# A graph attention layer: the first adjacency unit in sixteen transfers, and the start-up work dealt out anew

### What is the reference?

```
h  = relu(layernorm(x))
Wh = h @ W                                  # 8192 x 128
s1, s2 = Wh @ a[:128], Wh @ a[128:]
e  = leaky_relu(s1[:, None] + s2[None, :], 0.2)
attention = softmax(where(adj > 0, e, -9e15), axis=1)
out = x + elu(attention @ Wh)
```

### What was edited?

- Unit 0 is loaded by 16 transfers, four for each group, with a semaphore of their own, in place of four. ScalarE's half of x for chunk 2 is issued behind its half of unit 0.
- Unit 2 is issued by ScalarE in two parts, and so is unit 4; the second part comes later than the first.
- The vector `a` comes as one row, and two products turn it into columns; before, it came as two columns of 4-byte elements.
- An activation with Exp on a spare column stands ahead of the safe path.
- TensorE's warming products: 7 before the first transposes, 6 in place of 16 after products 0 and 1, and 14 after `wh` of group 0 is ready.
- VectorE: `z_of_products` before `second_words`; `take_products(1)` from before the first pass into it; the statistics of chunk 3 two steps later; `seeds(3)` in step 0 of the second pass in place of step 1.
- Chunk 2 is normalised by ScalarE in place of GpSimd, after unit 1's gates. TensorE's `turn(4)` comes at step 7 in place of 6, `turn` in chunk 1 at step 2 in place of 1.

```diff
+        def load_first_unit(eng, group, parts):
+            for b in parts:
+                rows = adj_runs[0][:, b, 0, :, group * RUN:(group + 1) * RUN]
+                eng.dma_start(raw[group * SQ:(group + 1) * SQ, 0, b * 4:(b + 1) * 4, :], rows).then_inc(unit0_in, 16)
...
             # SyncE
-            for k in range(2):
-                sp.dma_start(a21[:, 1 - k:2 - k], a[k * F:(k + 1) * F, :]).then_inc(a_in, 16)
+            sp.dma_start(a_row, a.rearrange("f o -> o f")).then_inc(a_in, 16)
...
-            for u in range(RAW_SLOTS):
+            load_first_unit(sp, 0, range(QUAD))
+            load_first_unit(sp, 1, range(QUAD))
+            load_rows(ROWS_BEHIND[0], (0, 1))
+            for u in range(1, RAW_SLOTS):
                 load_unit(sp, 0, u, (0, 1))
...
             # GpSimd
             late_variances(EARLY)
-            link(nc.gpsimd.tensor_scalar(mean[:, EARLY * STEPS:(EARLY + 1) * STEPS], late_total[:, :], 0.5, None, ALU.mult))
-
-            pool.wait_ge(xt_ready, 2)
-            normalise(EARLY, 0)
-            normalise(EARLY, 1)
...
             # ScalarE
-            for k in range(EARLY + 1):
+            for k in range(EARLY):
                 for group in (2, 3):
                     load_x(act, k, group)
-            load_unit(act, 0, 0, (2, 3))
+            for group in (2, 3):
+                load_first_unit(act, group, range(QUAD))
...
             deviations(0)
+            for group in (2, 3):
+                load_x(act, EARLY, group)
...
-            load_unit(act, 0, 2, (2, 3))
+            load_unit(act, 0, 2, (2,))
+            nc.scalar.activation(spare[:, :], identf[:, 0:1], ACT.Exp)
...
                     first_words()
+                    exp_rows(0)
+                    load_unit(act, 0, 2, (3,))
                     load_rows(2)
-                    exp_rows(0)
                     relu(2)
                     relu(3)
                     load_ahead(1)
                     for u in range(1, UNITS):
+                        if u == 2:
+                            load_unit(act, 0, 4, (2,))
                         form_gates(0, u)
-                        if 2 <= u < UNITS - 1:
+                        if u == 2:
+                            load_unit(act, 0, 4, (3,))
+                            load_rows(4)
+                        if 3 <= u < UNITS - 1:
                             load_ahead(u)
                         n = u // 2
                         if u == 1:
                             source_factors(2)
                             source_factors(3)
+                            normalise(2, 0)
+                            normalise(2, 1)
                             relu(4)
...
             # VectorE
                     for v in range(STEPS):
                         weigh_half(v)
                         if v == 1:
-                            statistics(3, 0)
-                        if v == 3:
-                            statistics(3, 1)
+                            take_products(1)
+                        if v in (3, 5):
+                            statistics(3, v // 2 - 1)
...
                         weigh_other_half(v)
-                        if v == 1:
+                        if v == 0:
                             seeds(3)
...
-                second_words()
                 z_of_products(0)
                 z_of_products(1).then_inc(z_ready, 1)
+                second_words()
                 take_products(0)
-                take_products(1)
                 seeds(EARLY)
...
             # TensorE
+            warm(7)
             turn(0)
             turn(1)
...
                 products(0)
                 products(1)
-                warm(16)
+                warm(6)
                 turn_z(0)
                 turn(2)
                 turn(3)
+                pe.wait_ge(wh_ready, 1)
+                warm(14, 4, slice(2 * FE, 512))
                 first_band()
```

More of the change, by code:

```diff
@@ L82, in graph_attention @@
         s2_all = big
+        a_row = weights[0:1, 0, 0:2 * F]
         xn = [hbuf.rearrange("p (t f) -> p t f", f=F), obuf[:, :].rearrange("p (t f) -> p t f", f=F)]
@@ L95, in graph_attention @@
         a21 = sb("a21", [P, 2])
+        spare = sb("spare", [P, 1])
         stats = sb("stats", [P, NT, 6])
@@ L145, in graph_attention @@
         raw_in = [sem(f"raw_in{k}") for k in range(RAW_SLOTS)]
+        unit0_in = sem("unit0_in")
+        UNIT0_PIECES = 4 * QUAD
         r_stored, r_in = sem("r_stored"), sem("r_in")
@@ L150, in graph_attention @@
         dve_chain, pool_chain, stats_done = sem("dve_chain"), sem("pool_chain"), sem("stats_done")
-        wt_turned, wt_ready, wa_done, wa_ready = (
-            sem("wt_turned"), sem("wt_ready"), sem("wa_done"), sem("wa_ready"))
+        wt_turned, a_turned, wt_ready, wa_done, wa_ready = (
+            sem("wt_turned"), sem("a_turned"), sem("wt_ready"), sem("wa_done"), sem("wa_ready"))
         squares_ready, norms_done, bias_ready, flag_ready = (
@@ L209, in load_unit, with landed @@
                               rows.rearrange("x b k q j -> x b (k q) j")).then_inc(raw_in[slot], 16)
+        def load_first_unit(eng, group, parts):
+            for b in parts:
+                rows = adj_runs[0][:, b, 0, :, group * RUN:(group + 1) * RUN]
+                eng.dma_start(raw[group * SQ:(group + 1) * SQ, 0, b * 4:(b + 1) * 4, :], rows).then_inc(unit0_in, 16)
+        def landed(band, u):
+            slot = u % RAW_SLOTS
+            return band * (UNITS // RAW_SLOTS * 64) + (u // RAW_SLOTS + (1 if slot else 0)) * 64
         def store_band(eng, band, groups, signal):
@@ L280, in general_path @@
                     load_rows(k, range(4))
-                for k in range(RAW_SLOTS):
+                sp.wait_ge(unit0_in, UNIT0_PIECES * 16)
+                for k in range(1, RAW_SLOTS):
                     sp.wait_ge(raw_in[k], 64)
@@ L460, in _ @@
             relu(1)
-            load_unit(act, 0, 2, (2, 3))
+            load_unit(act, 0, 2, (2,))
+            nc.scalar.activation(spare[:, :], identf[:, 0:1], ACT.Exp)
             def safe_path():
                 def form_gates(band, u):
-                    turn = u // RAW_SLOTS + 1
-                    act.wait_ge(raw_in[u % RAW_SLOTS], band * (UNITS // RAW_SLOTS * 64) + turn * 64)
+                    act.wait_ge(raw_in[u % RAW_SLOTS], landed(band, u))
                     if not isinstance(band, int) or band * UNITS + u >= GATE_SLOTS:
@@ L503, in first_words @@
                 def first_words():
-                    act.wait_ge(raw_in[0], 64)
+                    act.wait_ge(unit0_in, UNIT0_PIECES * 16)
                     nc.scalar.activation(gate[:, 0, :, 0:P], raw[:, 0, :, 0:P], ACT.Sign).then_inc(first_gates, 1)
@@ L609, in general_path @@
                 for n in range(1, CHUNKS):
-                    if n > EARLY:
+                    if n >= EARLY:
                         normalise(n, 0)
@@ L682, in _ @@
             nc.vector.tensor_copy(wt[:, :], ps[:, 4, 0:P]).then_inc(wt_ready, 1)
+            dve.wait_ge(a_turned, 1)
+            nc.vector.tensor_copy(a21[:, :], ps[:, 5, 0:2]).then_inc(wt_ready, 1)
             for part in range(2):
@@ L686, in _ @@
             dve.wait_ge(wa_done, 1)
-            link(nc.vector.tensor_copy(wext[:, F:FE], ps[:, 5, 0:2]))
+            link(nc.vector.tensor_copy(wext[:, F:FE], ps[:, 6, 0:2]))
             dve.sem_inc(wa_ready, 1)
@@ L759, in second_words @@
                 def second_words():
-                    dve.wait_ge(raw_in[0], 64)
+                    dve.wait_ge(unit0_in, UNIT0_PIECES * 16)
                     words = slice(P, 2 * P)
@@ L1052, in _, with warm @@
         def _(pe):
+            def warm(count, bank=2, columns=slice(0, BANK_TILES * FE)):
+                for k in range(count):
+                    nc.tensor.matmul(ps[:, bank, columns], tiny[:, :],
+                                     mean_rows[:, :, :].rearrange("p t f -> p (t f)")[:, 0:columns.stop - columns.start],
+                                     start=True, stop=True)
             pe.wait_ge(consts, 4)
@@ L1055, in _ @@
             nc.tensor.transpose(ps[:, 4, 0:P], wext[:, 0:F], identf[:, :]).then_inc(wt_turned, 1)
-            pe.wait_ge(wt_ready, 1)
-            pe.wait_ge(a_in, 32)
-            nc.tensor.matmul(ps[:, 5, 0:2], wt[:, :], a21[:, :], start=True, stop=True).then_inc(wa_done, 1)
+            pe.wait_ge(a_in, 16)
+            for k in range(2):
+                ins = nc.tensor.matmul(ps[:, 5, 1 - k:2 - k], a_row[:, k * F:(k + 1) * F], ones[0:1, 0:1],
+                                       start=True, stop=True)
+            ins.then_inc(a_turned, 1)
+            pe.wait_ge(wt_ready, 2)
+            nc.tensor.matmul(ps[:, 6, 0:2], wt[:, :], a21[:, :], start=True, stop=True).then_inc(wa_done, 1)
             pe.wait_ge(squares_ready, 1)
@@ L1064, in turn @@
                 n, odd = g // 2, g % 2
-                if g == 0 or n > EARLY:
```

(10 more changed lines are left out.)

### Where does the old version spend its time?

The page is one execution under the profiler, slowest core; times in us unless marked ns, Lnnn a source line. Parts: engine busy times, 40 slices in busy tenths (PEclk is TensorE's granted clock), DMA queues, the critical chain, the costliest instruction groups (busy, mean ns, idle before and its releaser), DMA issues.

```text
span 971.2 us, 20838 instructions
## 1 busy us (share of the span) xinstructions
PE 948.6 (98%) x8429; PEld 944.6 (97%) x8429; DVE 857.2 (88%) x911; ACT 525.1 (54%) x323; POOL 59.9 (6%) x140
## 2 busy tenths in 40 slices
PE   4899999999999999999999999999999999999997
PEld 3899999999999999999999999999999999999997
DVE  4999889899888988899888998889888998889985
ACT  3788654555455555465446545555544644556421
POOL 3764200000000000000000000000000000000000
PEclk9999999999999999999999999999999999999999
DMA  9999999999999999999999999999999999999900
GB/s 251 327 345 340 316 256 296 324 289 352 327 302 292 295 336 302 295 289 307 329 291 295 281 341 300 299 285 291 341 300 291 282 315 320 295 305 275 259 0 25
DMA packets 276947, 280.75 MB, mean 289 GB/s; under 512 B 9696, under 2 KB 272032, under 8 KB 276896
## 3 DMA queue, kind: packets, MB, share of 16 engines
q1 hardware_dynamic: 140272, 143.61, 53.4%
q10 hardware_dynamic: 136624, 136.50, 50.6%
HBM read 275.84 MB, written 4.23 MB: 288 GB/s over the span
## 4 chain that ended last, share of the span: by engine, by line
PE 94%; DVE 2%; DMA 1%; POOL 1%; SPq 1%; issue 0%; ACT 0%; DVEq 0%; POOLq 0%
PE ps L1110 81%; PE ps L1187 12%; DMA raw<-in_adj 1%; PE ps L1082 1%; PE ps L1072 0%; DVE weights L775 0%; POOL big L320 0%; SPq L199 0%; POOL big L319 0%; DVE wh L714 0%; DVE big L757 0%; SPq L208 0%; POOL root L344 0%; DVE stats L652 0%; POOL root L345 0%
## 5 line engine op out<-in xcount | busy, mean ns | idle before, releaser
L1110 PE MATMUL ps<-wh,weights 128*128 (+1 forms) x7040 | 789.3, 275 | 1.1 <-DVE weights L781 1.1
L1110 PEld LDWEIGHTS ps<-wh,weights 128*128 128x128 f32 x7040 | 787.7, 192 | 1.2 <-issue 1.2
L781 DVE SCALAR_TENSOR_TENSOR weights<-big,beta 128x1024 f32<-128x1024 f32 x504 | 632.8, 1275 | 90.9 <-PE ps L1110 78.1
L469 ACT ACTIVATE gate<-raw 128x4096 uint8<-128x4096 int32 x127 | 459.7, 3620 | 355.3 <-DVE big L757 315.3
L757 DVE STREAM_TRANSPOSE big<-gate 128x1024 int32<-128x1024 int32 x128 | 158.5, 1238 | 0.0
L1187 PE MATMUL ps<-wh,weights 128*128 (+1 forms) x1024 | 115.0, 275 | 0.0
L1187 PEld LDWEIGHTS ps<-wh,weights 128*128 128x128 f32 x1024 | 114.6, 192 | 0.2 <-DVE weights L781 0.2
L496 ACT ACTIVATE big<-ps,rden 128x128 f32<-128x128 f32 x56 | 15.3, 384 | 13.6 <-issue 13.6
L1133 PE MATMUL ps<-wh,weights 128*128 128x129 f32 x128 | 16.4, 279 | 2.4 <-DVE weights L775 1.5
L1133 PEld LDWEIGHTS ps<-wh,weights 128*128 128x128 f32 x128 | 15.1, 191 | 3.5 <-DVE weights L775 2.3
L596 ACT ACTIVATE big<-ps,last_rden 128x128 f32<-128x128 f32 x8 | 2.6, 367 | 28.4 <-DVE last_rden L917 28.3
(11 more groups left out here) (103 smaller groups left out, 159.5 us busy)
## 6 DMA issues: line engine op xcount, KB each, us to landing
raw<-in_adj ACTq DMA_DIRECT2D x256, 512.0 KB, 10.7
raw<-in_adj SPq DMA_DIRECT2D x256, 512.0 KB, 11.3
out_x<-obuf SPq DMA_DIRECT2D x28, 128.0 KB, 9.4
big<-r_rows SPq DMA_DIRECT2D x6, 512.0 KB, 15.6
xs<-in_x ACTq DMA_DIRECT2D x16, 128.0 KB, 9.9
xs<-in_x SPq DMA_DIRECT2D x16, 128.0 KB, 10.3
out_x<-obuf SPq DMA_DIRECT2D x6, 64.0 KB, 1.7
out_x<-obuf ACTq DMA_DIRECT2D x2, 64.0 KB, 2.5
```

The lines of the kernel that those rows point to most:

```text
L469: nc.scalar.activation(gate[:, u % GATE_SLOTS, :, :], raw[:, u % RAW_SLOTS, :, :], ACT.Sign)\
L781: nc.vector.scalar_tensor_tensor(weights[:, v % WT_SLOTS, :], rbc[:, half, :], beta[:, bass.ds(jt, 1)], turned_bytes[:, chunk, v // QUAD, ...
L1110: ins = nc.tensor.matmul(acc[half][:, t // BANK_TILES, t % BANK_TILES, 0:FD], weights[:, u % WT_SLOTS, t * P:(t + 1) * P], moving, start=s ...
```

### How fast was the old version?

| what | value |
|---|---|
| measured time, median of 3 | 972.01 us |
| profiled execution, its own time | 972.9 us |
| its span on the core | 971.2 us |
| TensorE busy | 948.6 us (98%) |
| VectorE busy | 857.2 us (88%) |
| ScalarE busy | 525.1 us (54%) |
| GpSimd busy | 59.9 us (6%) |
| read from HBM | 275.84 MB, 288 GB/s over the span |
| chain that ended last: TensorE at L1110 | 81% of the span |
| one activation of the normalisation (L423) | 483 ns |
| VectorE's statistics of a chunk (L652, 8 instructions at 13.88 us) | 1.65 us |
| z of two groups on VectorE (L721, 2 instructions) | 0.34 us |

### What was predicted before the run?

Chunk 1's first product was taken to bound the time, through unit 0's landing, VectorE and unit 3's landing. With unit 3 earlier, 0.8 us to spare plus VectorE's 1.8 gave 972.0 - 2.6 = 969.4 us, range 966.4 to 972.3.

### Faster or slower?

Change in run time: -0.22%.

The changed kernel takes 971.24 us (median of 11 runs, 969.0 to 972.54); the kernel before, run beside it, 972.67 us (median of 11, 971.49 to 974.21). The ratio is 0.9978, with a 95% interval of 0.9969 to 0.9987, so 0.22% or 2.1 us faster; the two medians lie 1.43 us apart, so the size is less certain than the direction. The profiled execution took 969.64 us, with a span of 968.0 us, and is one of the quickest.

What follows compares the result with a forecast made beforehand.

Steps and rivals of the forecast that it cites:

- the best chance: Whole kernel: chance of 0.60 for faster by over 0.2%, against 0.25 for within 0.2% and 0.15 for slower.
- the sum: Start of chunk 1: 0.8 + 1.8 = 2.6 us gained, less nothing at the end, so 972.0 becomes 969.4 us.
- only the start of chunk 1 matters: TensorE hardly waits from 50 us on; time moves only with chunk 1's first product, at 49.51 us before.
- unit 3 bounds it, with 0.81 us to spare: Before chunk 1: unit 3's gates end at 45.99 us, VectorE turns them at 46.80; more gain needs unit 3 earlier.
- VectorE's 1.8 us: First chunk: 1.3 us from the seeds' stall removed, about 0.5 us from z columns and factors' work moved away.
- the 0.8: Sum's first term: the 0.81 us unit 3's gates have to spare, the gain's limit unless unit 3 comes earlier.
- The second term: The sum's 1.8 us for VectorE, added to 0.8, given unit 3 about 1.5 to 2 us earlier.
- the transfers have room only at the start: Transfers: 231 GB/s in the first 20 us against 345 later; small pieces might recover 1.5 to 2 us.
- The slower way: Chunk 2's x lands after unit 0: everything slips 2.5 us against gains of 1.3, about 973.2 us; slower had chance 0.15.

### Why the prediction came out as it did

**The main cause.** The kernel became faster, by 0.22% or 2.1 us, because the new transfers bring the adjacency in earlier, and with it unit 3, the second 2 MB of chunk 1, whose gates (int32 turned into bytes on ScalarE) are what chunk 1's first product waits for. The new transfers alone, with all engines working as before, gave a ratio of 0.9984 (0.9974 to 0.9993); the engines' new work alone, with the old transfers, gave 1.0003 (0.9992 to 1.0014). With unit 0 put back into four transfers and all else changed, the ratio was 0.9998 (0.9985 to 1.0011), so with the engines' new work the gain needs the sixteen small transfers. The traces agree: the first 20 us moved 5.14, 5.28, 5.32 and 5.40 MB in the four executions with the new transfers, 4.62, 4.78 and 5.16 MB in the three with the old ones, and 4.94 MB with unit 0 alone put back. Unit 3's gates started at 39.77, 40.75, 39.28 and 40.23 us with the new transfers, at 42.37, 43.20 and 40.77 us with the old ones.

**The direction and the size.** I forecast 969.4 us from a base of 972.0, a gain of 2.6 us; measured were 2.1 us by the ratio (1.3 to 3.0 by its interval), and 971.24 us as the median, beside a base that itself came out at 972.67, so 1.43 us by the medians. The direction held, and the size to within its uncertainty: the 0.22% lies just over the 0.2% that I gave the best chance, and its interval reaches down to 0.13%. The terms did not all hold, and two misses worked against each other: the short profiled execution gained 3.2 us, more than the sum, and longer executions lost part of that to the clock and to later landings, of which the sum had nothing. That they came out near 2.6 us together is luck.

**That only the start of chunk 1 matters.** I took the time to move only by what moves that start. This held in the pair of profiled executions before and after: chunk 1's first product moved from 49.51 to 46.13 us, and the last product's end from 965.64 to 962.26, 3.38 us both times. It did not hold in general: the engines' new work with the old transfers started chunk 1 at 49.56 us, like the kernel before, and its span was 974.2 us against 971.2, because the products behind the start ran at half clock.

**That unit 3 bounds it, with 0.81 us to spare.** I said that unit 3's gates had 0.81 us to spare and that any gain beyond them needed an earlier landing. This held. In every kernel with the engines' new order the first product came 6.36 us behind the start of unit 3's gates (6.47 where 24 warming products ran up to it), and VectorE stood waiting for those gates for 1.16 to 3.61 us; before the change it was 7.14 us. The spare time was worth 0.78 us. With the old transfers and the stop of TensorE filled by 24 warming products, the engines' new work gave 0.6 us (ratio 0.9994, 0.9984 to 1.0003, which can't be told from nothing).

**VectorE's 1.8 us.** This is the step that failed most. The sum added 1.8 us for VectorE, from the stall ahead of the seeds (the first guesses for chunk 3's inverse roots) and the work taken out of its way, on top of the 0.8, provided that unit 3 came as much earlier. The two do not add: the 0.8 is what VectorE's own gain can bring while unit 3 lands as before, and the rest is the smaller of VectorE's further gain and the earlier landing. VectorE alone gained more than forecast: with the old transfers it came to unit 3's gates 3.28 us earlier. This was worth nothing beyond the spare time, as after the whole change it waited 1.16 us for the gates. With the old engine order and the new transfers those gates waited just 0.68 us for VectorE. The second term is the landing alone. Without the stop's effect, the kernels with the new and the old transfers had ratios of 0.9976 and 0.9994, which makes the transfers worth about 0.0018 x 972.7 = 1.75 us, with both intervals taken together some 0.2 to 3.3 us (the new transfers alone, with the old engine order, gave 1.6), near the 1.5 to 2 us that I had estimated. So the number came out, under the wrong engine's name.

**That the transfers have room only at the start.** I read this from 231 GB/s in the first 20 us against 345 later. It missed a dip: before the change the rate was 279 GB/s from 38 to 44 us, and 345 after it. By the bytes moved, an estimate, the fuller first 20 us brought unit 3 forward by 1.5 us (5.14 MB in place of 4.62, at 345 GB/s), and the missing dip by about 1.2 us (346 GB/s in place of 297 from 34 us to the landing). The new transfers alone still had the dip, with 271 GB/s from 38 to 44 us; what removed it was not tested by itself.

**The slower way.** I named as the risk that ScalarE's half of x for chunk 2 would land behind unit 0 and hold VectorE, for a time of about 973.2 us. It did hold VectorE, for 3.33 us until 17.74, with unit 0's gates begun on ScalarE at 17.67 us. It cost nothing at the end, as VectorE still came to unit 3's gates 1.16 us too early.

**What the prediction left out.** It gave no thought to how long TensorE stands before chunk 1. An earlier end of the first chunk, or a later landing of unit 3, lengthens that stop: it was 1.06 us before the change, 2.30 us in one execution after it and 4.25 us in another, in which the first chunk ended 0.97 us earlier and unit 3 landed 0.98 us later. In that one the granted clock was halved right behind the stop, as 32 products took 5.35 us in place of 3.81, a loss of 1.54 us. Of the changed kernel's 15 runs compared six had a mean granted clock of 0.999 or 1.0 and took 968.28 to 969.64 us, and nine had less and took 970.94 to 972.54; where the clock was low is known for one of the nine alone. The engines' new work alone shows it at its worst: a stop of 4.48 us, then 6.63 us for the 32 products, a median of 973.52 us with runs up to 975.91. With that stop filled by 24 warming products the 32 products took 3.73 us and the median was 971.96 us, though the ratios, 1.0003 and 0.9994, have overlapping intervals. Half clock and later landings, which come together because a later landing lengthens the stop, are the likely reason why the changed kernel gained 3.2 us in its short profiled execution and only 2.1 us over all. Filling the stop of the changed kernel itself gave 970.01 us and no run over 971.47, but a ratio of 0.9976 (0.9963 to 0.9988), which can't be told from 0.9978; how much a filled stop is worth there stays open. The Trainium skill, in "TensorE: Matmul & The Clock Gate", section "HAM oscillation — how this bites in real kernels", describes how waits for transfers between groups of products make the clock fall, so that the next group starts cold. By that rule the traces with stops of 3.48 us and more agree, with clocks of 0.77, 0.74 and 0.55 in the stages around chunk 1's start.

**What stays open.** Unit 3's landing differs between executions of the same transfers by up to 2.4 us (40.77 and 43.20 us), so how the 1.75 us divide between the pieces, the place of chunk 2's x and the split of units 2 and 4 was not sized. Undoing the pieces alone moved the landing by 1.2 us in one execution, from 39.77 to 40.97. And with unit 0 in pieces but the engines' old work, the first chunk had 16 products at half clock, in 3.63 us in place of 1.95; how much of the 0.68 us that unit 3's gates then waited for VectorE is due to this is not known.

### What carries over to other kernels?

Where one late transfer releases the stage in which TensorE becomes the limit, count a faster engine on the way there only up to the slack that the transfer's own chain has; the rest turns into idle time. Look then at TensorE's stop before that stage: if it grows to some microseconds, the first products behind it may run at half clock, and a gain turns into a loss. Cheap products in the stop kept the clock full in both traces that had them, while a gain in the time of many runs was not clear of noise; try them, and size such changes by many runs, because both the landing and the clock differ from one execution to the next.

### What did the runs show of the hardware?

- Stops of 2.30, 1.05 and 1.06 us in front of chunk 1 left the granted clock full; stops of 3.48, 4.25 and 4.48 us were followed by half clock, and products took 5.42, 5.35 and 6.63 us for 32 in place of 3.81. Behind the longest stop the clock was 0.55 on the mean from 50 to 56 us. The length of the stop is not all that counts: in the kernel with the new transfers alone a stop of 2.43 us in the first chunk was followed by 16 products in 3.63 us in place of 1.95.
- Three executions with the old transfers had unit 3's gates start at 42.37, 43.20 and 40.77 us; two of the changed kernel at 39.77 and 40.75, and two more with the new transfers at 39.28 and 40.23. The data and the order of the transfers were the same within each set. In five of these seven the core had moved 11.91 to 11.95 MB by then, in the other two 12.21 and 12.34.
- Between 13 and 17 us the DMA engines were busy throughout but moved 221 and 253 GB/s, with one queue having 0.16 of 0.89 MB and 0.32 of 1.01 MB; with both queues even, 35 to 40 us after the change, it was 346 GB/s.
